# First attention: the maxima of a pair of heads in one VectorE instruction over two PSUM banks

### Which function is being tuned?

```python
def _L0_xattn_ref(Q, K, V, Wq, bq, Wk, bk, Wv, bv, Wo, bo):
    q = _split_heads(Q @ Wq.T + bq)
    k = _split_heads(K @ Wk.T + bk)
    v = _split_heads(V @ Wv.T + bv)
    scores = jnp.einsum('bhqd,bhkd->bhqk', q, k) * scale
    attn = jax.nn.softmax(scores, axis=-1)
    ctx = jnp.einsum('bhqk,bhkd->bhqd', attn, v)
    ...
    return ctx @ Wo.T + bo
x = x + _L0_xattn_ref(_layernorm(x, axis=-1), ctx_1024, ctx_1024, ...)
x = x + _L0_ffn_ref(...)
x = x + _L1_xattn_ref(...)
x = x + _L1_ffn_ref(...)
```

### What was edited?

`ps_e`, two tiles of one bank each, becomes one tile of two banks. Both heads' matmuls of a pair are issued one after the other, behind one wait, and only the second raises the semaphore. One `tensor_reduce` over 100 x 2 x 361 elements replaces two over 100 x 361 and writes two maxima. The next pair's matmuls wait for that whole reduction. The counts of the waits follow.

```diff
--- before.py
+++ after.py
@@ -286,7 +286,7 @@
         o_raw = m.sb("o_raw", [P, 4 * S])
         o_inv = m.sb("o_inv", [P, 4 * S])
         o_t = m.sb("o_t", [P, 4 * S])
-        ps_e = [m.ps(f"ps_e{j}") for j in two]
+        ps_e = m.ps("ps_e", (P, 1024))
         ps_g = [m.ps(f"ps_g{j}", (P, 1024)) for j in two]
         ps_v = m.ps("ps_v")
         ps_x = m.ps("ps_x")
@@ -414,17 +414,17 @@
             dve.wait_ge(bo_done, 1)
             nc.vector.tensor_tensor(bo[:, :], ps_x[0:S, 0:D], bo[:, :], ALU.add).then_inc(bo_ready, 1)
 
-            def reduce(b, h):
-                n = b * H + h
-                dve.wait_ge(e_done, n + 1)
-                if b >= 2 and h % PAIRS == 0:
-                    dve.wait_ge(m_split, 2 * (b - 2) + h // PAIRS + 1)
-                nc.vector.tensor_reduce(neg_max[:, b % 2, h:h + 1], ps_e[n % 2][0:S, 0:NK], AX.X, ALU.max,
+            def reduce(b, s):
+                dve.wait_ge(e_done, b * PAIRS + s + 1)
+                if b >= 2 and s % 4 == 0:
+                    dve.wait_ge(m_split, 2 * (b - 2) + s // 4 + 1)
+                nc.vector.tensor_reduce(neg_max[:, b % 2, 2 * s:2 * s + 2],
+                                        ps_e[0:S, :].rearrange("p (j n) -> p j n", j=2)[:, :, 0:NK], AX.X, ALU.max,
                                         negate=True).then_inc(max_ready, 1)
 
             def split_max(b, half):
                 n = 2 * b + half
-                dve.wait_ge(max_ready, b * H + half * PAIRS + PAIRS)
+                dve.wait_ge(max_ready, b * PAIRS + half * 4 + 4)
                 if n >= 2:
                     dve.wait_ge(mt_done, n - 1)
                 at = slice(half * PAIRS, (half + 1) * PAIRS)
@@ -459,8 +459,7 @@
             for b in range(-2, NB + 1):
                 for s in range(PAIRS):
                     if exists(b + 1):
-                        reduce(b + 1, 2 * s)
-                        reduce(b + 1, 2 * s + 1)
+                        reduce(b + 1, s)
                     if s < 2 and exists(b + 2):
                         k_lower(b + 2, s)
                     if s == 0 and exists(b - 2):
@@ -587,12 +586,15 @@
                                            start=True, stop=True)
                 ins.then_inc(g_done, 1)
 
-            def for_max(b, h):
-                n = b * H + h
-                if n >= 2:
-                    pe.wait_ge(max_ready, n - 1)
-                nc.tensor.matmul(ps_e[n % 2][0:S, 0:NKE], qs[b // 2 % 2][0:96, h, b % 2 * S:b % 2 * S + S],
-                                 ks[b % 3][0:96, h // 2, 0:NKE], start=True, stop=True).then_inc(e_done, 1)
+            def for_max(b, s):
+                n = b * PAIRS + s
+                if n >= 1:
+                    pe.wait_ge(max_ready, n)
+                for j in two:
+                    ins = nc.tensor.matmul(ps_e[0:S, j * 512:j * 512 + NKE],
+                                           qs[b // 2 % 2][0:96, 2 * s + j, b % 2 * S:b % 2 * S + S],
+                                           ks[b % 3][0:96, s, 0:NKE], start=True, stop=True)
+                ins.then_inc(e_done, 1)
 
             def weighted(b, g):
                 if g == 0:
@@ -643,8 +645,7 @@
                         if s == 0:
                             pe.wait_ge(k_stacked[(b + 1) % 3], STACKED * ((b + 1) // 3 + 1))
                             pe.wait_ge(q_loaded[(b + 1) // 2 % 2], GROUP_Q * ((b + 1) // 4 + 1))
-                        for_max(b + 1, 2 * s)
-                        for_max(b + 1, 2 * s + 1)
+                        for_max(b + 1, s)
                     if s == 1 and exists(b - 1):
                         weighted(b - 1, 3)
                     if s in PV_STEPS and exists(b):
```

### Where does the old version spend its time?

How to read it: one execution, slowest core, us unless ns; L and a number is a source line. 1 busy time by engine, 2 the same in 40 slices (tenths; PEclk the granted TensorE clock), 3 DMA queues, 4 the chain that set the end, 5 groups by cost and what they waited for, 6 DMA issues and landing times. The chain is left out here.

```text
span 3036.3 us, 53374 instructions
## 1 busy us (share of the span) xinstructions
PE 2540.2 (84%) x18417; PEld 2251.7 (74%) x18417; DVE 1722.3 (57%) x3587; ACT 1100.2 (36%) x2213; POOL 1050.3 (35%) x932
## 2 busy tenths in 40 slices
PE   4488888888744888367999999993599999999999
PEld 2266666666644888346999999993599999999998
DVE  6455656565573766443555555553555555555555
ACT  1144344344333666113444444441233333333332
POOL 2322222222145666603323323321233333333333
PEclk9588889889856999788999999995799999999999
DMA  3443433343134555201000000002000000000001
GB/s 102 115 86 83 91 81 83 82 91 77 31 124 141 183 182 184 69 11 52 17 18 19 16 18 19 18 2 88 21 17 16 16 16 14 12 16 16 16 16 43
DMA packets 109244, 174.42 MB, mean 57 GB/s; under 512 B 21892, under 2 KB 92492, under 8 KB 103500
## 3 DMA queue, kind: packets, MB, share of 16 engines
q1 hardware_dynamic: 95756, 148.87, 17.8%
q0 software_dynamic: 13376, 24.07, 2.8%
HBM read 110.09 MB, written 26.87 MB: 45 GB/s over the span
## 5 line engine op out<-in xcount | busy, mean ns | idle before, releaser
L2043 POOL TENSOR_TENSOR e_hid_s<-e_hid,e_hid_s 128x512 fp32r<-128x512 f32 (+1 forms) x231 | 271.5, 1175 | 536.8 <-ACT e_hid_s L2103 536.8
L2072 DVE TENSOR_TENSOR e_hid<-e_sg,e_ps_u 128x512 f32<-128x512 f32 (+1 forms) x231 | 145.6, 630 | 385.0 <-ACT e_sg L2096 319.3
L422 DVE TENSOR_REDUCE a_neg_max<-a_ps_e 100x1 f32<-100x361 f32 x512 | 247.9, 525 | 202.8 <-PE a_ps_e L594 202.6
L61 PE MATMUL a_ps_x<-a_wv_s,a_ctx_s 128*128 128x512 f32 (+2 forms) x1152 | 274.5, 380 | 101.9 <-DVE a_o_t L448 81.1
L61 PE MATMUL e_ps_g<-all_x_s,e_w_s 128*128 128x512 f32 (+1 forms) x1386 | 325.5, 370 | 31.0 <-POOL e_w_s L2035 31.0
L2056 DVE SCALAR_TENSOR_TENSOR all_acc<-e_ps_d,e_wt,all_acc 128x256 f32<-128x256 f32 x825 | 343.1, 476 | 1.2 <-PE e_ps_d L61 1.1
L61 PEld LDWEIGHTS e_ps_d<-e_w_s,e_hid_s 128*128 128x128 f32 x2475 | 325.3, 190 | 12.2 <-POOL e_hid_s L2043 2.0
L61 PE MATMUL e_ps_d<-e_w_s,e_hid_s 128*128 128x256 f32 x2475 | 332.5, 282 | 1.4 <-POOL e_hid_s L2043 1.4
L61 PE MATMUL e_ps_u<-all_x_s,e_w_s 128*128 128x512 f32 (+1 forms) x1386 | 320.1, 366 | 0.0
L61 PEld LDWEIGHTS a_ps_x<-a_wv_s,a_ctx_s 128*128 128x128 f32 (+1 forms) x1152 | 195.9, 210 | 148.2 <-DVE a_o_t L448 90.9
L61 PEld LDWEIGHTS e_ps_g<-all_x_s,e_w_s 128*128 128x128 f32 x1386 | 240.9, 190 | 54.5 <-POOL e_w_s L2035 31.2
(11 more groups left out here) (205 smaller groups left out, 4607.6 us busy)
## 6 DMA issues: line engine op xcount, KB each, us to landing
w_w<-in_w SPq DMA_DIRECT2D x40, 1024.0 KB, 6.9
a_ks<-a_kt_s SPq DMA_DIRECT2D x384, 90.2 KB, 2.1
e_w<-in_we SPq DMA_DIRECT2D x33, 384.0 KB, 3.0
a_ctx<-in_ctx POOLq DMA_DIRECT2D x32, 361.0 KB, 3.5
a_ctx<-in_ctx SPq DMA_DIRECT2D x32, 361.0 KB, 3.4
a_qs<-q_parts SPq DMA_DIRECT2D x96, 100.0 KB, 3.9
q_parts<-q_q_s SPq DMA_DIRECT2D x16, 400.0 KB, 2.5
sorted_in<-rt_zero SPq DMA_DIRECT2D x4, 1280.0 KB, 8.5
```

Source lines behind the costliest of these rows:

```text
L61: ins = nc.tensor.matmul(out, x, y, start=first and n == 0, stop=last and n == len(parts) - 1)
L422: nc.vector.tensor_reduce(neg_max[:, b % 2, h:h + 1], ps_e[n % 2][0:S, 0:NK], AX.X, ALU.max, negate=True).then_inc(max_ready, 1)
L2043: nc.gpsimd.tensor_tensor(hid_s[q][1][:, 0:cols], hid[q][:, 0:cols], hid_s[q][0][:, 0:cols].bitcast(F32), ALU.subtract).then_inc(hid_low, 1)
L2072: nc.vector.tensor_tensor(hid[q][:, 0:cols], sg[q][:, 0:cols], ps_u[q][:, 0:cols], ALU.mult).then_inc(hid_ready, 1)
```

### How fast was the old version?

| | |
|---|---|
| median of 3 runs | 3034.99 us (3031.8 to 3038.06) |
| profiled execution, its own time | 3037.97 us |
| its span in the profile | 3036.3 us |
| PE busy | 2540.2 us (84%) |
| VectorE (DVE) busy | 1722.3 us (57%) |
| ScalarE (ACT) busy | 1100.2 us (36%) |
| GpSimd (POOL) busy | 1050.3 us (35%) |
| L422 TENSOR_REDUCE, 512 of 100x361 | 247.9 us, mean 525 ns |
| 300 to 400 us, PE, VectorE busy | 82.58, 62.50 us |
| L594 MATMUL for the maxima, 298 of 96x362 from 300 to 700 us | 80.2 us, mean 353 ns |
| 500 to 600 us, PE, VectorE busy | 83.33, 60.77 us |

### What did the forecast say?

In the first attention TensorE was busy 83%, with VectorE's matmul waits as slack. Saving 17 us mostly where VectorE idles, and adding 2.5 to 5 us through later maxima, gave 3038 us, range 3029 to 3049.

### Faster or slower?

Slower: a run takes 2.0% more time than it did.

The kernel after took 3095.42 us (median of 4 runs, 3091.34 to 3099.37), the kernel before 3035.8 us (4 runs) beside it: a ratio of 1.0198, interval 1.018 to 1.0216, so about 60 us slower. My range ended at 3049 us.

What follows compares the result with a forecast made beforehand.

Steps and rivals of the forecast that it cites:

- the reduction's own time: On VectorE, one reduction over 722 takes 0.90 us against 0.97 us for two: 17 us less over 256 pairs, nearly all idle.
- the maxima come about 0.08 us later: In the first attention, the reduction starts after the pair's second matmul, so its maxima are ready about 0.08 us later.
- the chain before the division: On VectorE before the division, 0.31 us of slack waiting for the sums (L615) was claimed to keep this chain from moving.
- The one cost in the sum: In the last of eight steps, the key projection waits 0.08 to 0.15 us longer in 31 batches: 2.5 to 5 us slower.
- The rival cost: In the follow-ups, pair reduction and pair release themselves cost about 60 us, starting after the second matmul; no chance given.

### Why was the prediction wrong?

The kernel took 3095.42 us against 3035.8 us before (ratio 1.0198, 1.018 to 1.0216), where 3038 us with a range of 3029 to 3049 us was forecast.

**The main cause.** VectorE's small subtraction in the split of the maxima (L433, 100x8, both inputs in SBUF) now starts 0.04 to 0.06 us after GpSimd's subtraction of the context (L363, 1.72 us) instead of 0.04 to 0.06 us ahead of it, in 29 of 32 batches, and is held until that one ends: 1.70 us instead of 0.17 us. The division of the softmax sums stands right behind it, and TensorE waits for the division: 3.94 us a batch instead of 2.70 us. With GpSimd's subtraction made to wait for VectorE's, and the rest of the change left in, the kernel took 3037.45 us, and with the division put ahead of the split 3038.79 us. In the kernel before, without any of the change, one extra copy of 0.17 us ahead of the split gave 3085.05 us.

**Right: the reduction's own time.** Forecast was 0.90 us for one instruction over both banks instead of 0.97 us for two; it took 906 ns, and all of them 231.9 us instead of 247.9 us.

**Right: the maxima come about 0.08 us later.** The reduction starts 0.52 us after the pair's first matmul instead of 0.37 us, and L433 1.67 us instead of 1.59 us after it: 0.08 us.

**Wrong: the chain before the division does not move.** The forecast took the 0.31 us in which VectorE waited for the sums as a reserve that takes up 0.08 us. That holds only if each instruction keeps its duration when it starts later. I had read VectorE and TensorE in that step, but not GpSimd, whose subtraction started 0.04 us after L433. The delay of 0.08 us became 1.5 us in one instruction; the reserve went into it, and the division started 1.25 us later than the sums allowed (509.56 against about 508.31, with the same 0.04 us after the sums' end at 508.27 as before). Over the whole run TensorE waited 34.5 us more for it.

**Missed: the clock behind the wait.** The forecast had no term for it. Of the 61.3 us between the two profiled executions, 34.5 us are waiting for the division and 25.4 us are TensorE being busy longer over the same 18417 matmuls. In the 8 us after the wait the granted clock was 0.79 or about 0.60 in the kernel before (batches of about 21.2 and 22.5 us in turn, two of the one to one of the other), and 0.58 to 0.59 in 25 of 28 batches of the kernel after (batches of 23.9 us). A clock of 0.59, as a share of 2.4 GHz, means mostly the lower level of 1.2 GHz. With the extra copy in the kernel before, the waiting was the same (34.7 us more) but TensorE was busy only 13.9 us longer, with batches of 22.4 to 23.8 us. So the second part is not set by the wait alone; what else sets it was not tested.

**The size of the term that was forecast.** The one cost in the sum was a delay of 0.08 to 0.15 us a batch in the last step, where the reduction leads through the split and the output's addition to the key projection; it was forecast to give 2.5 to 5 us. In the trace the output's addition starts 1.76 us after the pair's matmuls instead of 1.67 us (499.50 against 497.74 us after, 516.75 against 515.08 us before). Between two kernels in which GpSimd's subtraction is made to wait for VectorE's, so that nothing collides, one with per-head and one with pair reduction, the medians differ by 0.7 us (3036.74 and 3037.45 us), less than the spread of either (7 and 9 us over ten runs). So the term is there in the trace, but too small to be confirmed in the time. In the one with pair reduction the division's reserve shrank from 0.31 to 0.21 us and TensorE's waits for the division stayed the same (81.2 against 81.1 us): without the collision the reserve does take up the delay.

**The rival cost, not found.** That starting after the second matmul and waiting for the whole pair costs the time is excluded by the same pair of kernels. TensorE's own waits for a reduction came to 3.4 us in 5 waits over the whole run of the kernel after, against 0.6 us in 2 before.

### What carries over to other kernels?

Before moving an instruction by even 0.1 us, look at what the *other* engine starts within that distance. A VectorE instruction with two inputs in SBUF beside a GpSimd instruction that reads SBUF is a tie to settle on purpose: with a semaphore, or by order, so that the short one on the critical path comes first. Here one semaphore wait on GpSimd, free in itself (3036.74 us with it in the kernel before), took 58 us off the changed kernel (3095.42 to 3037.45 us). The Trainium skill has the rule in its page "SBUF — State Buffer", section "Summary: rules for kernel authors": the second of the two to be issued blocks until the first is done, so the one to be moved is the one that is off the critical path. The runs here agree for VectorE as the second, both with GpSimd's instruction moved (3037.45 us) and with the division put ahead of the split (3038.79 us).

A reserve read from one idle time is a reserve for a shift, not for a longer instruction. When a group's mean rises but its smallest member doesn't (166 ns smallest, 168 ns median, 1739 ns largest over 64), read it one by one before averaging.

### What did the runs show of the hardware?

A VectorE instruction that is held by GpSimd shows in the trace as busy, not as waiting: 64 executions of L433 filled 10.68 us before and 55.10 us after, and no wait is listed for them. These are the same instructions in the stretch from 90 to 900 us, before and after (stretch, length, VectorE's busy time, clock, DMA share, GB/s; the clock is a mean over more than this attention's steady batches):

```profile
90.00:900.00 810.00, 10.68 (x64) 0.83 0.37 84
```

```profile
90.00:900.00 810.00, 55.10 (x64) 0.84 0.34 73
```

GpSimd loses nothing either way: L363 took 1.72 us (1697 to 1758 ns) whether L433 had just started ahead of it or was held by it. A start that is 0.03 us late is enough to lose (502.66 against 502.63 with the extra copy), and one 0.04 us early is enough to win.

An instruction with a single SBUF input can be held too. In the kernel before, the cast that makes the high part of the maxima (L431) took 0.17 us in 63 of its 64 executions. The other one, for the first batch's maxima, started 0.15 us after L363 and ended 0.02 us after it:

```profile
142.37 1.72 POOL L363 TENSOR_TENSOR a_ctx_s<-a_ctx,a_ctx_s 128x724 fp32r<-128x724 f32 x1 [17.22 <-ACT a_ctx_s L485]
142.52 1.59 DVE L431 CAST a_m<-a_neg_max 100x8 fp32r<-100x8 f32 x1
```

The division's reciprocal, whose input is in PSUM, is not held: with the division ahead of the split it started 0.43 us after L363 and took its usual 2.66 us.

A reduction over two PSUM banks in one instruction costs 906 ns for 722 elements a partition, against 525 ns for 361. The second 361 thus cost 381 ns, 1.06 ns each, and by that rate an estimated 144 ns are fixed. Issued back to back, two single ones take 0.97 us together instead of 1.05 us, so they hide 0.08 us of that, over half.
